# Macaron layer (FFN, paged attention, FFN) on 8 cores: a regrouped head stage and shorter routing chains

## The chip, the cores and the metric

One Trainium2 chip, all 8 cores, each on its own 1024 of the 8192 tokens. A core has TensorE (PE), VectorE (DVE), ScalarE (ACT), GpSimd (POOL) and SyncE (SP), each with its own instruction stream; they wait for one another through semaphores. The metric is the device time of one execution in microseconds, that of the slowest core.

## The reference, cut to what matters

```python
x = x + 0.5 * ffn(layernorm(x), A, B, Wr, br)
x = x + attn(layernorm(x), Wq, Wo, kv_cache, block_table)
x = x + 0.5 * ffn(layernorm(x), A, B, Wr, br)

def ffn(x, A, B, Wr, br):            # 8 experts of rank 16, all active
    scores = 8 * softmax(x @ Wr.T + br)
    low = einsum('bsd,hrd->bshr', x, A)
    return 2 * einsum('bshr,hor,bsh->bso', low, B, scores)

def attn(x, Wq, Wo, kv_cache, block_table):
    q = rope((x @ Wq) in 32 heads of 128)
    K, V = gathered blocks: 8 kv heads, 8192 keys of 128, each for 4 query heads
    return softmax(q @ K.T / sqrt(128)) @ V @ Wo
```

x is (2, 4096, 4096) float32. There is no causal mask.

## The kernel before, in words

A core holds its tokens as two halves of CH = 512 tokens ("u" counts query jobs, "f" FFN passes: f = 0 and 2 are the first and last FFN of half 0, f = 1 and 3 those of half 1). Everything is kept transposed: a tile is 128 of the 4096 features by 512 tokens, DT = 32 tiles make x. The LayerNorm isn't applied ahead of a product; the sums of x and of its squares are made by TensorE (`stat4`), and the mean and the reciprocal deviation RS are put in afterwards.

The work has three stages.

**Head** (functions `head` of each engine). SP loads x of half 0 in 8 pieces of 1 MB, straight as float32. POOL loads, casting to bf16, the router weights WRX, the four quarters of A ("at"), B ("bt", 2 pieces into BT), and weight quarters of the query projection (`load_w`, 1024 columns of bf16 each, 256 KB, in a ring WR of NQ = 6 slots). ACT casts each tile of x to bf16 (L832), DVE squares it (L1024), PE multiplies it with A (L498) and adds the statistics (`stat4`, L477). Then comes the routing chain, a row of short steps on 128x512 tiles that wait for one another: ACT copies the sums (L834, into STS); PE spreads mean, mean square and logits over the partitions with float32 matmuls (L509 to L511); `chain_mean` copies the mean (L800); `chain_var` squares it and subtracts (L952, L955); `chain_rstd` makes RS by Ln and Exp (L804, L806); `chain_logit` (L960, L962); `chain_exp` (L810); PE sums over the experts (L513); `chain_denom` inverts by Ln and Exp (L814, L816); `chain_low` makes the weighted low-rank tile LOWP in four DVE steps (L967 to L972); PE makes the mean of the output from BBAR, the mean of B's rows, which DVE has made with a reduction over all of BT (L1026 to L1032); `chain_shift` makes M1 (L978 to L982). Then a loop over the 32 output tiles: PE makes a tile of the FFN's output (L524, L527), DVE adds x and writes it to RA (L1039), ACT squares it (L847), and PE, four tiles behind, multiplies it with Wq for both of the first two query heads (L537) and adds the squares every fourth tile. At the end ACT copies the sums, and `rotate` (L871 to L873) brings the query sums and their swapped halves to one buffer QE, `chain_norm` makes RS, `tables` (L988, L989) multiplies the rotary table TAB with RS, and `rope` (L999, L1004) makes QT, for u = 0 and then for u = 1 in the same buffer.

**Main loop**, 2048 ticks T (32 head pairs n of 64 key tiles): PE makes scores (L558, L559) two ticks ahead, ACT their exponentials (L861), DVE adds them up (L1057), PE the contexts (L573, L576). Between these the timetable `timetable()` gives PE further jobs by tick: query projections of later heads (L685), the output projection of half 0, and the FFNs of f = 1 and f = 2 with their chains. The first of those, query job u = 2, begins at tick 0 with weight quarter 12; quarter 18 is first used at tick 35.

**Tail**: the output projection of half 1 (L731), the routing chain of f = 3 (same functions), and 32 output tiles (L760, L1116, stores by SP).

What sets the order of the transfers: POOL's stream is one list. In the head it is WRX, quarters 0 to 3, BT, quarters 4 and 5, a wait for all of x, quarters 6 to 9, the keys and values of the first kv head in 8 pieces each (`load_kv`; quarters 10 and 11 after the second), quarters 12 to 17, then x of half 1 into RB (4 pieces of 1 MB in bf16). `load_w(w)` waits until quarter w - 6 has been used (sWr >= w - 5), and whatever stands behind it in the list waits too. WSRC says what each quarter holds, `q_count` after how many quarters a query is complete.

## Time and profile before

| | |
|---|---|
| three runs | 3153.6, 3156.88, 3269.28 us; median 3156.88 us |
| profiled execution | 3153.5 us |
| its span, slowest core (core 2) | 3151.9 us; the other cores 3137.2 to 3151.6 us |
| busy share of the span | PE 94%, ACT 76%, DVE 75%, POOL 11% |
| mean granted clock of TensorE | 0.983 to 0.986 |

The span is from a core's first to its last instruction. A matmul's duration overlaps that of the next: of back-to-back matmuls of 512 columns one begins every 0.22 us at the full clock and every 0.43 us at the half one. All times in the text are counted from the start of the span.

### The profile page before, as it was taken

The numbers are of one execution on the slowest core, as the hardware profiler recorded it, in microseconds if no ns is written. First come the engines' busy times: TensorE is split into PE (matmuls) and PEld (weight loads), VectorE is DVE, ScalarE is ACT, GpSimd is POOL, SyncE is SP. The second block draws the span as 40 slices with busy tenths as digits, with TensorE's granted clock in tenths as the row PEclk, the third lists the DMA queues.
The fourth block names the chain that finished last, engine by engine and source line by source line (L and its number), as shares of the span: only waits on it lengthen the run. The fifth ranks groups of instructions, "written<-read, shape, count | busy, mean of one in ns | idle before, by whom it ended". The sixth has DMA issues, their size and how long they took to land.

```text
span 3151.9 us, 52478 instructions; the slowest of 8 cores (3137.2 to 3151.9 us)
## 1 busy us (share of the span) xinstructions
PE 2953.4 (94%) x14321; PEld 1242.8 (39%) x14608; DVE 2368.7 (75%) x2220; ACT 2400.3 (76%) x2407; POOL 350.8 (11%) x668
## 2 busy tenths in 40 slices
PE   3899999999999999999999999999999899997997
PEld 1343433433333343433444444444444334433442
DVE  3688887888667778989788888888889777871003
ACT  3699988988878899999777777777778789882111
POOL 1111110101010101010111112121111201000000
PEclk9999999999999999999999999999999999998998
DMA  8844442535352435353877869687686925446443
GB/s 180 137 64 74 68 81 42 87 59 103 77 104 59 78 54 91 55 94 70 143 146 133 146 129 172 129 145 150 123 155 129 162 39 85 135 156 223 144 134 134
DMA packets 159635, 353.80 MB, mean 112 GB/s; under 512 B 18816, under 2 KB 18944, under 8 KB 152064
## 3 DMA queue, kind: packets, MB, share of 16 engines
q0 software_dynamic: 95616, 181.71, 40.3%
q1 hardware_dynamic: 63312, 167.94, 16.3%
q8 instruction: 136, 2.23, 0.3%
q14 instruction: 139, 1.14, 0.1%
q10 hardware_dynamic: 432, 0.79, 0.1%
HBM read 456.92 MB, written 58.85 MB: 164 GB/s over the span
## 4 chain that ended last, share of the span: by engine, by line
PE 68%; ACT 11%; issue 8%; DMA 6%; DVE 5%; ACTq 0%; SPq 0%; DVEq 0%; another core or an unknown queue 0%; POOL 0%; POOLq 0%
PE px L685 17%; PE ps L558 10%; ACT P L861 10%; PE pca L573 10%; PE ps L559 9%; PE pcb L576 9%; PE ps L731 7%; DMA QE<-QE 3%; DVE ACC L1057 3%; PE px L595 1%; PE px L585 1%; DMA RC<-x 1%; DMA WR<-wq 1%; DVE QE L999 1%; PE px L477 1%
## 5 line engine op out<-in xcount | busy, mean ns | idle before, releaser
L861 ACT ACTIVATE P<-ps,COL 128x1024 bf16<-128x1024 f32 x2048 | 2226.0, 1113 | 394.6 <-PE ps L559 284.5
L1057 DVE TENSOR_TENSOR ACC<-ACC,P 128x1024 f32<-128x1024 f32 x1669 | 1950.5, 1220 | 238.1 <-ACT P L861 222.9
L558 PE MATMUL ps<-QT,KT 128*128 128x512 bf16 x2008 | 763.5, 380 | 70.3 <-ACT P L861 55.3
L559 PE MATMUL ps<-QT,KT 128*128 128x512 bf16 x2013 | 765.6, 380 | 3.5 <-issue 0.8
L573 PE MATMUL pca<-P,VT 128*128 128x512 bf16 x2002 | 763.5, 381 | 4.0 <-issue 1.3
L576 PE MATMUL pcb<-P,VT 128*128 128x512 bf16 x1990 | 756.8, 380 | 5.8 <-issue 3.7
L558 PEld LDWEIGHTS ps<-QT,KT 128*128 128x128 bf16 x2048 | 199.4, 97 | 460.1 <-issue 311.2
L685 PE MATMUL px<-RA,WR 128*128 128x512 bf16 x938 | 310.3, 380 | 3.6 <-DVE M L982 2.5
L685 PE MATMUL px<-RB,WR 128*128 128x512 bf16 x1026 | 307.4, 382 | 5.6 <-DMA WR<-wq 2.7
L1159 POOL DMA_DIRECT2D WR<-wq x256 | 135.4, 529 | 1534.9 <-PE px L685 1288.7
L573 PEld LDWEIGHTS pca<-P,VT 128*128 128x128 bf16 x2048 | 199.9, 98 | 252.2 <-issue 19.9
L685 PE MATMUL px<-RC,WR 128*128 128x512 bf16 x1031 | 296.6, 379 | 1.1 <-issue 0.2
L576 PEld LDWEIGHTS pcb<-P,VT 128*128 128x128 bf16 x2048 | 200.8, 98 | 216.6 <-issue 8.2
L559 PEld LDWEIGHTS ps<-QT,KT 128*128 128x128 bf16 x2048 | 200.1, 98 | 163.0 <-issue 3.0
L1053 DVE TENSOR_TENSOR ACC<-P 128x1024 f32<-128x1024 bf16 x64 | 78.3, 1224 | 105.6 <-ACT P L861 105.5
L685 PEld LDWEIGHTS px<-RB,WR 128*128 128x128 bf16 x1056 | 102.9, 98 | 134.7 <-issue 14.9
L685 PEld LDWEIGHTS px<-RC,WR 128*128 128x128 bf16 x1056 | 103.2, 98 | 125.2 <-issue 1.1
L999 DVE TENSOR_TENSOR QE<-QE,TAB 128x1024 f32<-128x1024 f32 x64 | 78.3, 1223 | 88.9 <-DMA QE<-QE 86.7
L685 PEld LDWEIGHTS px<-RA,WR 128*128 128x128 bf16 x960 | 93.6, 98 | 121.3 <-issue 10.7
L731 PE MATMUL ps<-RA,KT 128*128 128x512 bf16 x502 | 115.6, 386 | 12.8 <-DVE RA L1062 12.2
L1159 POOL DMA_DIRECT2D WR<-wo x128 | 67.5, 528 | 493.5 <-PE px L685 390.7
L731 PE MATMUL ps<-RA,VT 128*128 128x512 bf16 x502 | 112.4, 379 | 0.5
(170 smaller groups left out, 1170.9 us busy)
## 6 DMA issues: line engine op xcount, KB each, us to landing
WR<-wq POOLq DMA_DIRECT2D x256, 256.0 KB, 4.7
KT<-kt POOLq DMA_DIRECT2D x128, 256.0 KB, 6.7
VT<-vt POOLq DMA_DIRECT2D x128, 256.0 KB, 6.3
WR<-wo POOLq DMA_DIRECT2D x128, 256.0 KB, 5.5
wob<-WR SPq DMA_DIRECT2D x128, 256.0 KB, 7.0
LBC<-linv SPq DMA_DIRECT2D x32, 512.0 KB, 6.1
XST<-x SPq DMA_DIRECT2D x64, 256.0 KB, 5.5
KT<-wob SPq DMA_DIRECT2D x16, 1024.0 KB, 5.5
```

Source lines behind the costliest of these rows:

```text
L477: mm = t.matmul(bank[32 * q:32 * q + 32, :], wt, mv, start=first, stop=last)
L558: t.matmul(PS[T % 2][:, 0:512], k, tile(QT, q), start=True, stop=True)
L559: t.matmul(PS[T % 2][:, 512:1024], k, tile(QT, q + 1), start=True, stop=True).then_inc(sS, 1)
L573: t.matmul(pca[:, :], v, P[:, p:p + 512], start=(j == 0), stop=(j == NK - 1))
L576: t.matmul(pcb[:, :], v, P[:, p + 512:p + 1024], start=(j == 0), stop=(j == NK - 1)).then_inc(sC, 1)
L685: mm = t.matmul(px[:, :], wq(w, m % 8), mv, start=(s == 0), stop=(m == DT - 1))
L731: mm = t.matmul(SB4[i % 4], TWT[i % 4][:, j * 128:(j + 1) * 128], tile(RA, j), start=False, stop=(j == DT - 1))
L861: a.activation(P[:, p:p + 1024], PS[T % 2][:, :], AF.Exp, bias=SHC, scale=ISQ).then_inc(sExp, 1)
L999: own(v.tensor_tensor(QE[:, :], QE[:, :], TAB[:, :], ALU.mult))
L1053: v.tensor_tensor(acc, tile(P, (T - 1) % NP, 1024), p, ALU.add).then_inc(sAdd, 1)
L1057: v.tensor_tensor(acc, acc, p, ALU.add).then_inc(sAdd, 1)
L1159: g.dma_start(WR[:, s:s + 1024], src[:, k * 1024:(k + 1) * 1024]).then_inc(sW[w % NQ], 16)
```

## The change

The edits, all but the chain functions in the head:

1. BT, quarters 4 and 5 and the rotary table are no longer loaded before or beside x: POOL waits for all of x, and loads then B in a second layout ("btt", into P), BT, and the quarters from 4 on. ACT issues TAB's load after its casts.
2. The row sums of A that DVE needs as NSA and NSW are made on PE between the tiles, not ahead of them.
3. The mean of B's rows comes from 32 one-column matmuls over btt, in place of DVE's reduction.
4. The chains (all four passes): the square of the mean is made by ACT from PSUM (`chain_mean`); the logit's first step doesn't wait for RS; `chain_low` is split, so that its products with RS are made before the softmax is done, and only one multiplication stands behind it (`chain_weigh`). STS and GT change roles.
5. In the head the shift is accumulated by PE on top of the mean (`pca`, start by SELM, stop by BBAR), so `chain_shift` has one step fewer for f = 0.
6. The two query heads aren't made side by side: e = 0 follows the output tiles, e = 1 starts nine tiles later and has 19 of its tiles left when the output tiles are done, the last 11 of them behind the matmul of the statistics. The quarters are loaded in that order (HEADQ).
7. The first two queries are rotated with the plain table, each in a buffer of its own (QE, CST), and multiplied with RS at the end; `tables(0)` comes after them.

```diff
-for _k in range(4):
-    WSRC += [("q", 0, _k), ("q", 1, _k)]
+HEADQ = [(0, 0), (0, 1), (1, 0), (0, 2), (0, 3), (1, 1), (1, 2), (1, 3)]
+WSRC += [("q", e, k) for e, k in HEADQ]
...
-    return QUARTER[("q", u)] + 4 if u >= 2 else 11 + u
+    return QUARTER[("q", u)] + 4 if u >= 2 else (9, 12)[u]
...
                 for i in range(DT):
+                    if i % 8 == 0:
+                        t.wait_ge(sW[i // 8], 16)
+                        for k in range(i, i + 8):
+                            mm = t.matmul(pca[:, 0:1], wq(i // 8, k % 8), ONE[:, 0:1],
+                                          start=(k == 0), stop=(k == DT - 1))
...
                 t.matmul(SB4[1], SELE, STS, start=True, stop=True).then_inc(sE2, 1)
+                t.wait_ge(sColV, 2)
+                t.matmul(pca[:, :], SELM, STS, start=True, stop=False)
                 t.matmul(SB4[2], SELL, STS, start=True, stop=True).then_inc(sLgt, 1)
                 t.wait_ge(sEx, 1)
                 t.matmul(SB4[3], OO[:, :], M1[:, :], start=True, stop=True).then_inc(sDen, 1)
+                for i in range(DT):
+                    if i % 16 == 0:
+                        t.wait_ge(sBTt[i // 16], 16)
+                    mm = t.matmul(pcb[:, 16:17], tile(P, i, 128), ONE[:, 0:1],
+                                  start=(i == 0), stop=(i == DT - 1))
+                mm.then_inc(sBS, 1)
...
+                for i in range(DT):
+                    if i >= 4:
+                        t.wait_ge(sOA, i - 3)
+                    if i % 16 == 0:
+                        t.wait_ge(sBTl[i // 16], 16)
+                    t.matmul(SB4[i % 4], tile(BT, i, 128), low_of(0), start=True, stop=False)
...
+                    if i >= 4:
+                        query(0, i - 4)
+                    if i >= 13 and i % 3 != 0:
+                        query(1, k1)
+                        k1 += 1
+                    if i >= 9 and i % 4 == 1:
+                        squared(i - 6)
+                for k in range(DT - 4, DT):
                     t.wait_ge(sOA, k + 1)
+                    query(0, k)
+                squared(DT - 5)
+                for k in range(k1, k1 + 3):
+                    query(1, k)
+                squared(DT - 1)
+                for k in range(k1 + 3, k1 + 8):
+                    query(1, k)
                 t.wait_ge(sSts, 2)
                 t.matmul(pca[:, :], SELQ, STS, start=True, stop=True).then_inc(sEq, 1)
+                for k in range(k1 + 8, DT):
+                    query(1, k)
...
                 a.wait_ge(sMean, f + 1)
+                a.activation(GT, bank, AF.Square).then_inc(sMsq, 1)
                 a.activation(MF, bank, AF.Copy).then_inc(sMuv, 1)
...
             def chain_logit(f, bank):
+                v.wait_ge(sMuv, f + 1)
                 v.wait_ge(sLgt, f + 1)
+                own(v.scalar_tensor_tensor(STS, MF, NSW, bank, ALU.mult, ALU.add))
+                wait_own()
                 v.wait_ge(sRst, {0: 1, 1: 3, 2: 5, 3: 6}[f])
-                own(v.scalar_tensor_tensor(GT, MF, NSW, bank, ALU.mult, ALU.add))
-                wait_own()
-                v.tensor_tensor(GT, GT, RS[:, :], ALU.mult).then_inc(sLgv, 1)
+                v.tensor_tensor(STS, STS, RS[:, :], ALU.mult).then_inc(sLgv, 1)
...
-                v.wait_ge(sNrmA, f + 1)
-                own(v.tensor_tensor(GT, M1[:, :], GT, ALU.mult))
+                own(v.scalar_tensor_tensor(GT, MF, NSA, bank, ALU.mult, ALU.add))
                 wait_own()
                 own(v.tensor_tensor(GT, GT, RS[:, :], ALU.mult))
-                own(v.scalar_tensor_tensor(STS, MF, NSA, bank, ALU.mult, ALU.add))
+
+            def chain_weigh(f):
+
                 wait_own()
+                v.wait_ge(sEx, f + 1)
+                own(v.tensor_tensor(GT, GT, M1[:, :], ALU.mult))
+                wait_own()
+                v.wait_ge(sNrmA, f + 1)
                 v.tensor_tensor(low_of(f), STS, GT, ALU.mult).then_inc(sLowp, 1)
...
+                v.wait_ge(sTabL, 16)
+                for u in range(2):
+                    b = QH[u]
+                    v.wait_ge(sHs, 2 * (u + 1))
+                    v.tensor_tensor(b[:, 0:CH], PX[u][:, :], TAB[:, 0:CH], ALU.mult).then_inc(sRot, 1)
+                    own(v.tensor_tensor(b[:, CH:2 * CH], b[:, CH:2 * CH], TAB[:, CH:2 * CH], ALU.mult))
+                    wait_own()
+                    v.wait_ge(sRot, u + 1)
+                    own(v.tensor_tensor(b[:, 0:CH], b[:, 0:CH], b[:, CH:2 * CH], ALU.add))
+                    wait_own()
+                    v.wait_ge(sRst, 2)
+                    v.tensor_tensor(tile(QT, u), b[:, 0:CH], RS[:, :], ALU.mult).then_inc(sQT, 1)
                 tables(0)
-                rope(0)
-                rope(1)
...
             for w in range(4):
                 load_w(w)
+            for k in range(8):
+                g.wait_ge(sX[k], 16)
+            for k in range(2):
+                g.dma_start(P[:, k * 2048:(k + 1) * 2048],
+                            btt_d[:, k * 2048:(k + 1) * 2048]).then_inc(sBTt[k], 16)
             for k in range(2):
                 g.dma_start(BT[:, k * 2048:(k + 1) * 2048],
-                            bt_d[:, k * 2048:(k + 1) * 2048]).then_inc(sBTl, 16)
+                            bt_d[:, k * 2048:(k + 1) * 2048]).then_inc(sBTl[k], 16)
             for w in range(4, NQ):
                 load_w(w)
-            for k in range(8):
-                g.wait_ge(sX[k], 16)
```

## Rows read from the trace of the kernel before

**Rows 1.** Page: queues (packets, MB, share), exponentials (count, us, mean ns), issues.

```profile
q0 software_dynamic: 95616, 181.71, 40.3%
q1 hardware_dynamic: 63312, 167.94, 16.3%
...
L861 ACT ACTIVATE P<-ps,COL 128x1024 bf16<-128x1024 f32 x2048 | 2226.0, 1113 | 394.6 <-PE ps L559 284.5
...
WR<-wq POOLq DMA_DIRECT2D x256, 256.0 KB, 4.7
```

**Rows 2.** Chain of waits in order of time: start, us, what; its longest piece.

```profile
4.24 31.96 DMA RC<-x
```

**Rows 3.** Timeline, PE and ACT: start us, us, what, idle time before and its releaser.

```profile
35.73 0.35 PE L485 MATMUL pca<-ONE,WR 128*128 128x1 bf16 x8 [3.99 <-DMA WR<-at]
...
42.81 2.19 ACT L832 ACTIVATE RA<-RC 128x512 bf16<-128x512 f32 x4 [4.33 <-DMA RC<-x]
...
48.94 2.19 ACT L832 ACTIVATE RA<-RC 128x512 bf16<-128x512 f32 x4 [3.94 <-DMA RC<-x]
...
54.02 0.60 ACT L834 ACTIVATE XST<-px 128x512 f32<-128x512 f32 x1 [2.89 <-PE px L477]
```

**Rows 4.** Landing of BT's two loads, us from issue (issued at 4.3 and 4.8).

```profile
DMA to landing us min/median/max: 37.8/40.7/43.6
```

**Rows 5.** Windows of 10 us: busy by engine, then PEclk, DMA share, GB/s.

```profile
50.00:60.00 10.00, 6.72 (x35) 2.02 (x34) 8.93 (x14) 2.43 (x6) 3.67 (x7) 1.00 0.95 107
60.00:70.00 10.00, 1.17 (x2) 0.31 (x3) 4.18 (x6) 3.19 (x5) 0.00 (x0) 0.63 0.66 112
...
110.00:120.00 10.00, 1.92 (x5) 0.53 (x6) 4.92 (x6) 3.09 (x5) 0.00 (x0) 0.52 1.08 168
```

**Rows 6.** Timeline, DVE, the routing chain of the head.

```profile
52.97 4.41 DVE L1026 TENSOR_REDUCE COL<-BT 128x1 f32<-128x4096 bf16 x1
...
59.11 0.69 DVE L955 TENSOR_TENSOR XST<-ps,XST 128x512 f32<-128x512 f32 x1 [0.17 <-DVE XST L952]
...
61.45 0.75 DVE L960 SCALAR_TENSOR_TENSOR XST<-XST,COL,ps 128x512 f32<-128x512 f32 x1 [1.65 <-ACT RS L806]
...
68.31 0.69 DVE L972 TENSOR_TENSOR LOWP<-XST 128x512 bf16<-128x512 f32 x1
```

**Rows 7.** Timeline, PE and ACT in the same chain.

```profile
54.76 1.10 PE L509 MATMUL ps<-XST,SEL 128*128 128x512 f32 x2 [0.85 <-ACT XST L834]
...
63.09 0.72 ACT L810 ACTIVATE M<-XST,COL 128x512 bf16<-128x512 f32 x1 [1.75 <-DVE XST L962]
...
65.32 0.63 ACT L816 ACTIVATE XST<-XST 128x512 f32<-128x512 f32 x1
```

**Rows 8.** Timeline, the first output tile (PE) and the last (DVE).

```profile
72.28 0.58 PE L527 MATMUL ps<-M,NEG 128*128 128x512 bf16 x1 [2.34 <-DVE M L982]
...
102.34 0.69 DVE L1039 TENSOR_TENSOR RA<-ps,RC 128x512 bf16<-128x512 f32 x1 [0.17 <-PE ps L527]
```

**Rows 9.** Timeline, ACT, the copy of the second sums at the head's end.

```profile
105.94 0.60 ACT L849 ACTIVATE XST<-pcb 128x512 f32<-128x512 f32 x1 [0.65 <-PE pcb L477]
```

**Rows 10.** Timeline, PE, first scores and first query matmul of the main loop.

```profile
117.58 0.59 PE L558 MATMUL ps<-QT,KT 128*128 128x512 bf16 x1 [9.80 <-DVE QT L1004]
...
120.75 0.63 PE L685 MATMUL px<-RA,WR 128*128 128x512 bf16 x1
```

**Rows 11.** DMA issues from 129 to 130 us: load of quarter 18.

```profile
WR<-wq POOLq DMA_DIRECT2D x1, 256.0 KB, 21.1
```

**Rows 12.** Timeline, DVE, the tail's chain and its first output tiles.

```profile
3116.55 0.69 DVE L955 TENSOR_TENSOR XST<-pcb,XST 128x512 f32<-128x512 f32 x1 [0.32 <-PE pcb L751]
3118.88 0.75 DVE L960 SCALAR_TENSOR_TENSOR XST<-XST,COL,ps 128x512 f32<-128x512 f32 x1 [1.64 <-ACT RS L806]
...
3125.74 0.69 DVE L972 TENSOR_TENSOR LOWP<-XST 128x512 bf16<-128x512 f32 x1
3127.27 9.66 DVE L1116 TENSOR_TENSOR RB<-ps,RB 128x512 f32<-128x512 f32 x16 [0.84 <-PE ps L760]
```

More of the change, by code:

```diff
@@ L379, in build_program @@
         sCn = [sem(f"sCn{k}") for k in range(3)]
-        sBTl, sWRX = sem("sBTl"), sem("sWRX")
+        sBTl = [sem(f"sBTl{k}") for k in range(2)]
+        sBTt = [sem(f"sBTt{k}") for k in range(2)]
+        sWRX, sMsq, sBS = sem("sWRX"), sem("sMsq"), sem("sBS")
         sXB = [sem(f"sXB{k}") for k in range(4)]
@@ L481, in head @@
                 t.wait_ge(sMem, 1)
-                for k in range(4):
-                    t.wait_ge(sW[k], 16)
-                    for i in range(8 * k, 8 * k + 8):
-                        t.matmul(pca[:, 0:1], wq(k, i % 8), ONE[:, 0:1],
-                                 start=(i == 0), stop=(i == DT - 1))
                 t.wait_ge(sWRX, 16)
@@ L507, in head @@
                               i == 1, i == DT - 1).then_inc(sStA, 1)
+                    if i == 12:
+                        t.wait_ge(sCn[0], 16)
+                        t.wait_ge(sColV, 1)
+                        t.matmul(pcb[:, 8:9], SELL[0:32, :], WCS[0:32, :],
+                                 start=True, stop=True).then_inc(sCol, 1)
                 t.wait_ge(sSts, 1)
@@ new lines, in head, with query @@
+                t.matmul(pca[:, :], BBAR[:, :], low_of(0), start=False, stop=True).then_inc(sShf, 1)
+                def query(e, k):
+                    w = 4 + HEADQ.index((e, k // 8))
+                    if k % 8 == 0:
+                        t.wait_ge(sW[w % NQ], 16 * (w // NQ + 1))
+                    mm = t.matmul(PX[e][:, :], wq(w, k % 8), tile(RA, k),
+                                  start=(k == 0), stop=(k == DT - 1))
+                    if k % 8 == 7:
+                        mm.then_inc(sWr, 1)
@@ new lines, in squared @@
+                def squared(k):
+                    t.wait_ge(sSqA2, k + 1)
+                    stat4(pcb, [(ONE[:, :], sqa(k - 3 + q)) for q in range(4)],
+                          k == 3, k == DT - 1).then_inc(sStA, 1)
+                k1 = 0
+                for i in range(DT):
[4 more added lines that the diff above has]
+                    t.matmul(SB4[i % 4], tile(BT, i, 128), low_of(0), start=True, stop=False)
+                    if i == 0:
+                        t.wait_ge(sM1, 1)
+                    t.matmul(SB4[i % 4], NEG[:, :], M1[:, :],
+                             start=False, stop=True).then_inc(sOutA, 1)
+                    if i >= 4:
[5 more added lines that the diff above has]
+                        squared(i - 6)
@@ L977, in chain_shift @@
                 v.wait_ge(sDen, f + 1)
+                if f == 0:
+                    own(v.tensor_copy(M1[:, :], bank))
+                    wait_own()
+                    v.tensor_tensor(M1[64:128, :], bank[64:128, :], M1[64:128, :],
+                                    ALU.subtract).then_inc(sM1, 1)
+                    return
                 own(v.tensor_tensor(MF, bank, MF, ALU.add))
@@ L1035, in head @@
                 chain_low(0, px0[:, :])
+                own(v.memset(BBAR[:, :], 1.0))
+                chain_weigh(0)
+                v.wait_ge(sBS, 1)
+                own(v.tensor_scalar(BBC, pcb[:, 16:17], 1.0 / D, None, ALU.mult))
+                wait_own()
+                v.tensor_scalar(BBAR[:, :], BBAR[:, :], BBC, None, ALU.mult).then_inc(sColV, 1)
                 chain_shift(0, pca[:, :])
```

100 lines of the change are left out of this document (35 added, 65 removed).

## The prediction

> **What bounds the kernel now.** I read the page first, for the queues; then the chain of waits; then the timeline of the first 150 us and of the last 60 by engine; then windows over the same stretches. The page's queues give prices of transfers. q0, POOL's casting loads, moved 181.71 MB in 40.3% of 3151.9 us, which is 1270 us, so 143 GB/s: a unit of 256 KB costs 1.83 us of all engines. q1, SP's plain loads, moved 167.94 MB in 514 us, 327 GB/s: 1 MB of x costs 3.2 us [rows 1]. The chain of waits opens with a single piece, 31.96 us of waiting for x [rows 2]: the head is bound by transfers until x has landed, then by a row of short steps in line, then by PE's loop. The main loop from 117.58 on is paced by PE and ACT and depends on nothing in absolute time, so what the head saves is saved at the end, unless a load that it needs comes late. The main loop isn't changed but for two chains. So the sum is one over seven stretches.
>
> **The change part by part.**
>
> *Arrival of x.* The last two pieces are taken up at 42.81 and 48.94 us [rows 3], 6.1 us apart, twice the 3.2 that one costs alone, and in just that time BT's halves land (42.1 and 48.4 us [rows 4]). Two workings. By what is taken away ahead of 48.94: BT, 4 units, and a bit of quarter 4, together 4.3 x 1.7 = 7.3 us (between the 1.83 of rows 1 and a faster unit), and TAB, 0.52 MB at 327 GB/s, 1.6 us: x lands at 40.0. By turns: A's last quarter had landed at 35.7 [rows 3] and now lands about 1.5 us earlier, 34.2; 2.15 pieces of x are then open, at 3.1 us each: 40.9. I take 40.5, a gain of 8.4. Bounds: at worst x is held up by something that isn't the engines, and only TAB's 1.6 us come back; at best 10.
>
> The Trainium skill (DMA: Bandwidth & Descriptors, section on queues, rings and completion order) says that each DMA engine takes turns between the queues that have work, a packet at a time. By that rule taking work away early changes little and only an empty second queue gives x its full pace; this is the working by turns, 40.9 instead of 40.0.
>
> *From the last piece to the copy of the sums.* 48.94 to 54.02, 5.1 us now [rows 3], since DVE's squares lag: PE began with x only when A's last quarter was there, 35.7 us [rows 3]. With the sums of A's rows spread between the tiles PE follows x, and what is left is four casts of 0.55, one square, and the last pair's matmuls: 4.0 us. Gain 1.1 (bounds 0 and 1.6).
>
> *Chain to LOWP.* Now from 54.02 to 69.00 (68.31 + 0.69), 15.0 us [rows 3, 6]. Counted from the copy's start, s: PE's float32 matmul of the mean begins at s + 0.74 and each of them takes 0.86 to 0.93 at the full clock [rows 7]; ACT's square ends at s + 2.5, the mean square's matmul at s + 2.7; the subtraction runs at s + 2.8 instead of s + 5.1 (59.11 [rows 6]). The reduction of 4.41 us [rows 6] costs the path only some 1.6 us of these 2.3, since it began before the chain; the rest is the squaring, 0.69 and its wait. RS is ready at s + 5.0. The logit matmul now stands behind one more of 0.86, ends at s + 4.3, and the logit's first step at s + 5.15; the second begins at s + 5.3, so M1's exponential at s + 6.1 instead of s + 9.1 (63.09 [rows 7]): gain 3.0. From there Exp, sum over experts, Ln, Exp take 2.9 (65.95 - 63.09 [rows 7]) in both; then one step of 0.69 instead of four that lasted until 69.00, LOWP's own beginning 2.36 after ACT was done instead of 0.1: gain 2.2. DVE has its three early steps (0.75, 0.69, 0.69) inside those 2.9 us. LOWP is done at s + 9.8: gain 5.2.
>
> *LOWP to the first output tile.* The mean of B's rows now needs btt: issued when x is there, 2.9 us of latency (4.7 less 1.8 [rows 1]), 4 units: landed at 10.2 us after x. PE reaches these matmuls 11.0 after x (4.0, and 7.0 of the chain): hidden, by 0.8 us. But the two short DVE steps that make BBAR stand behind LOWP, 0.7 us, which just eats what the dropped step of chain_shift gives (0.8): gain 0.1. The first output tile is then at x + 16.9, that is 57.4 instead of 72.28 [rows 8]. BT's first half lands at x + 13.8 (needed at 16.4), quarter 4 at x + 19.1 (needed at 20.1): hidden, but closely.
>
> *Output loop.* 72.28 to 103.03, 30.75 us [rows 8], at 0.86 us a tile (four matmuls) and 0.43 more every fourth. PE's count is the same after the change, but work moves behind the loop. Tiles 0 to 3: 3.4 us. Tiles 4 to 12: three matmuls, 0.65 each (DVE does an add in 9.66/16 = 0.60 [rows 12], so it follows): 5.8. Tiles 13 to 31: 3 x 19 + 13 = 70 matmuls of 0.216, 15.1. Six sums of squares, 2.6. With the last add 27.4 us: gain 3.4 (bounds 2 and 5).
>
> *End of the head.* From the last add (103.03) to the first scores 14.55 us [rows 8, 10]; the second sums are copied 2.9 after the add [rows 9]. After, from the last add z: the last sums wait for four squares that can start only behind the sums before them, so the copy is at z + 3.95, 1.0 later; swapped halves of query 0 to z + 5.8; the statistic's matmul behind five query matmuls, RS at z + 7.6; the last 11 query matmuls to z + 8.3; swapped halves of query 1 to z + 9.6; then on DVE two products, an add, a product with RS: QT at z + 12.6. Scores at z + 12.7: gain 1.8 (bounds 0 and 4). The tables' two steps, 1.3 us of DVE, move behind; DVE's first add waits for tick 1's exponentials, 3 us later, so this is hidden. TAB, now asked for when the casts are done, has over 40 us to land.
>
> Sum of the head: 8.4 + 1.1 + 5.2 + 0.1 + 3.4 + 1.8 = 20.0; first scores at 97.6.
>
> *First ticks.* Here cover gets thin. Behind x POOL's list is now one train: btt 4 units, BT 4, quarters 4 to 9, four of keys and values, quarters 10 and 11, twelve of keys and values, quarter 12: 33 units. At 1.8 it brings quarter 12 at x + 2.9 + 59.4 = x + 62.3. PE wants it 3.2 us after the first scores (120.75 against 117.58 [rows 10]), at x + 60.2. So 2.1 us of stall. Quarter 11 must also wait until quarter 5 is used (tile 19 of the loop, x + 32), and the twelve loads of keys and values stand behind it in POOL's list; the train reaches them at x + 35, so this costs nothing. Against the stall: before, PE came out of a gap of 9.8 us at half clock (0.52 in 110 to 120 us [rows 5, 10]); now the gap is 4.4 us. Net I put a loss of 1.5 (bounds: gain 2, loss 8). Quarter 18 is behind x of half 1 (16 units): it landed at 150.4 (129.3 + 21.1 [rows 11]); tick 35 lies 2.2 + 35 x 1.13 = 41.8 us behind the first scores (an exponential takes 1.11 [rows 1]), then at 159.4, now at x + 98.9 and with the stall x + 101. 39 units at 1.8 and x of half 1 at 1.56 (168 GB/s in 110 to 120 us [rows 5]) bring it at x + 98.1: hidden.
>
> *Clock.* PE now works in bursts while x lands. In the trace the granted clock fell to 0.63 where PE had 1.17 us of work in ten [rows 5]. Between 37 and 44 us PE has nearly unbroken work, so I expect the full clock in the chain, but should its float32 matmuls run at 1.2 GHz each takes 1.72, and the logit step comes 3.3 us later. I put a loss of 1.0.
>
> The Trainium skill (TensorE: Matmul & The Clock Gate, "What's actually happening") has the slow clock as the default which only activity lifts; by that rule, with the bursts counted as no activity, the whole 3.3 us would be lost and the sum would be 2.3 us smaller.
>
> *Chains in the main loop* (f = 1, 2): ACT has one step of 0.6 more each, DVE one less; ACT and DVE steps are laid out by tick with slack. Loss 0.5 (bounds: 2.5 lost, 1 gained).
>
> *Tail.* The subtraction there began at 3116.55, held by the matmul and not by the squaring [rows 12], so that step gives nothing. The logit's first step, 0.75 + 0.1 behind RS (3118.88 [rows 12]), goes: 0.85. Behind the softmax one step stands for four, as in the head: LOWP's last step begins 2.25 before 3125.74 [rows 12]. Gain 3.1 (bounds 2.3 and 3.5), straight at the end.
>
> Total: 20.0 - 1.5 - 1.0 - 0.5 + 3.1 = 20.1 us. The profiled execution took 3153.5 (its span 3151.9 and 1.6 around it), which gives 3133.4. The two close runs are 3153.6 and 3156.9, whose middle lies 1.7 above the profiled one: I forecast 3135.
>
> **The rivals.**
>
> A. *x lands hardly earlier.* If x's pace is set by memory that eight cores read at once, and not by the engines, 1.6 us come instead of 8.4: 6.8 less, 3142. For it: no row here shows x's pace with nothing beside it. Against: the pieces come 6.1 us apart just while BT lands [rows 3, 4], as engines shared by two would give.
>
> B. *The train behind x is late.* For it: from 50 to 60 us, right behind x, the loads ran at 107 GB/s with the engines 95% busy [rows 5], 2.45 us a unit. At a mean of 2.0 us, quarter 12 lands at x + 69, 8.8 late, and quarter 18 (39 units at 2.0, then 16 at 1.56) at x + 106, 7 late, which is no more: 6.7 us more than in my sum, and 2 us of waiting for btt in the chain: 3144. Against: 1.83 over the whole run [rows 1] and 1.6 in the stretch of 110 to 120 (168 GB/s [rows 5]).
>
> C. *The same train, so late that the kernel is slower.* If 2.45 us a unit holds throughout, PE stalls for quarter 12 at x + 84 (24 late) and again for quarter 18, 55 units behind x, at x + 137.7 against 98.9: 38.8 us lost in all where 1.5 are counted, 37 on top of 3135: 3172. It outweighs the gain from 2.14 us a unit on (2.9 + 55 x 2.14 - 98.9 = 21.7, against 20.1 + 1.5). Against it: 112 GB/s with 66% busy in the next ten us is already 1.5 us a unit [rows 5].
>
> D. *The change doesn't shorten the chains*: other waits (the logit matmul behind the added one, half clock) take the place of the removed ones. Head chain and tail then give 3 instead of 8.3: 3140.
>
> **How the numbers follow.** Forecast 0.66 (its own range 3126 to 3143); A 0.12; B 0.10; D 0.08; C 0.02; better than all of it, with x at 38.5 and a warm start, 0.02. A to D's times but C's lie inside 3124 to 3150, which I give as range. A measurement of this kernel can tell about 2% from no change, 63 us here; even the sum of all best bounds (some 35 us) isn't that. Faster by over 2%: 0.01; within 2%: 0.97; slower by over 2%, which would need C and more: 0.02.
>
> **What would show it.** In the profile after: the last casts (L832 before) start near 40.5 us with the pieces 3 us apart; the copy of the sums near 44.5; LOWP near 54; first output tile near 57.4; last add near 85; first scores near 97.6; ACT has no wait beside PE's sums longer than 3 us in the chain; the first L685 matmul waits about 2 us for a load of WR; the tail's LOWP is 3.1 us sooner after its copy of the sums. Wrong: x beyond 45 us (A); PE waiting for WR or KT more than 5 us before tick 40 (B, C); first scores past 103; the main loop (first scores to tail) longer by more than 5 us.

## The result, and the profile after

Measured side by side with the kernel before, the changed kernel takes 3145.56 us (median; lowest 3135.16), the kernel before 3158.68. The ratio is 0.9952, with a 95% interval from 0.9937 to 0.9968: some 15 us less (10 to 20), which against the 2% bound is no change. Some executions of every kernel had a lower granted clock on cores of one die or of both (in the profiled one here cores 6 and 7, from before 70 us on): the medians count them, the ratios don't, the means below leave such cores out, and five of the experiments have no ratio for lack of enough others. I read core 2, the core whose rows stand ahead of the prediction, and means over cores 0 to 5 (before: over all eight).

Spans of the changed kernel, by core:

```profile
core 1: 3122.0 us, clock 0.984
core 2: 3132.8 us, clock 0.983
core 3: 3120.0 us, clock 0.985
...
core 5: 3138.2 us, clock 0.982
core 6: 3163.9 us, clock 0.971
```

The head on ACT: the last pieces of x, the copy of the sums, the steps of the chain (start, us, line, what, idle time before and its releaser):

```profile
36.44 2.19 ACT L865 ACTIVATE RA<-RC 128x512 bf16<-128x512 f32 x4 [2.76 <-DMA RC<-x]
39.46 2.19 ACT L865 ACTIVATE RA<-RC 128x512 bf16<-128x512 f32 x4 [0.84 <-DMA RC<-x]
41.91 0.63 ACT L865 ACTIVATE RA<-RC 128x512 bf16<-128x512 f32 x1 [0.26 <-DMA RC<-x]
...
45.35 0.60 ACT L868 ACTIVATE XST<-px 128x512 f32<-128x512 f32 x1 [1.25 <-PE px L481]
47.28 0.60 ACT L833 ACTIVATE XST<-ps 128x512 f32<-128x512 f32 x1 [1.34 <-PE ps L516]
```

And on DVE, from the subtraction to LOWP, then the first add and the last:

```profile
48.15 0.69 DVE L989 TENSOR_TENSOR XST<-ps,XST 128x512 f32<-128x512 f32 x1 [3.46 <-PE ps L517]
...
54.56 0.69 DVE L1012 TENSOR_TENSOR LOWP<-XST 128x512 bf16<-128x512 f32 x1 [0.60 <-ACT XST L850]
...
59.35 0.69 DVE L1085 TENSOR_TENSOR RA<-ps,RB 128x512 bf16<-128x512 f32 x1 [1.27 <-PE ps L558]
...
86.51 1.34 DVE L1085 TENSOR_TENSOR RA<-ps,RC 128x512 bf16<-128x512 f32 x2 [0.61 <-PE ps L558]
```

Against [rows 3, 6, 8]: the last piece of x at 41.91 instead of 48.94 and 2.5 us behind the one before it instead of 6.1; LOWP done at 55.25, 9.9 us after the copy's start instead of 15.0; the last add starts at 87.2 (the second of that pair) instead of 102.34. Then PE and ACT at the first scores:

```profile
100.64 0.59 PE L591 MATMUL ps<-QT,KT 128*128 128x512 bf16 x1 [4.68 <-DVE QT L1097]
...
108.44 0.58 PE L718 MATMUL px<-RA,WR 128*128 128x512 bf16 x1 [4.42 <-DMA WR<-wq]
```

```profile
104.12 1.11 ACT L895 ACTIVATE P<-ps,COL 128x1024 bf16<-128x1024 f32 x1 [0.25 <-PE ps L592]
110.83 1.11 ACT L895 ACTIVATE P<-ps,COL 128x1024 bf16<-128x1024 f32 x1 [5.60 <-PE ps L592]
```

The scores come 16.9 us sooner than [rows 10], but the first projection matmul on quarter 12 now waits 4.42 us for its weights and ACT's fourth exponential 5.60. POOL's list says why:

```profile
70.08 0.54 POOL L1217 DMA_DIRECT2D WR<-wq  x1 [20.32 <-PE px L538]
77.00 0.53 POOL L1217 DMA_DIRECT2D WR<-wq  x1 [6.38 <-PE px L538]
77.52 0.54 POOL L1224 DMA_DIRECT2D KT<-kt  x1
...
83.77 1.17 POOL L1217 DMA_DIRECT2D WR<-wq  x2
```

Windows of the same core (busy by engine, then PEclk, DMA share, GB/s):

```profile
35.00:40.00 5.00, 2.94 (x16) 0.61 (x14) 1.77 (x5) 2.73 (x6) 0.00 (x0) 0.84 0.97 365
...
75.00:80.00 5.00, 5.00 (x30) 2.10 (x27) 3.51 (x6) 3.56 (x7) 3.00 (x6) 1.00 0.64 91
...
105.00:110.00 5.00, 1.56 (x4) 0.58 (x5) 1.42 (x2) 0.23 (x1) 0.00 (x0) 0.50 1.12 178
```

Quarter 11 goes into the buffer of quarter 5, which the loop has used only at tile 19 (before, with another order of the quarters, at tile 11). POOL stands there until 77.00; the twelve loads of keys and values and quarter 12 stand behind it. The engines have a hole (0.64 busy, 91 GB/s in 75 to 80 us); after it the thirteen loads behind quarter 11 need until 108.4 us, 31.4 us from quarter 11's issue. Before, quarter 11 was issued at 84.1 and quarter 12 had landed at 115.9, 31.8 us later.

Means of each stretch, in us, from every core's timeline (by starts; LOWP and the last add by their ends, the first output tile by its add):

| stretch | before | after | change | forecast |
|---|---|---|---|---|
| start to last piece of x | 49.5 | 40.8 | -8.7 | -8.4 |
| to copy of the sums | 4.9 | 3.8 | -1.1 | -1.1 |
| to LOWP | 15.0 | 9.7 | -5.3 | -5.2 |
| to first output tile | 4.0 | 3.9 | -0.1 | -0.1 |
| output loop | 30.2 | 27.9 | -2.2 | -3.4 |
| to first exponential | 15.7 | 13.9 | -1.8 | -1.8 |
| to tick 5 | 7.4 | 11.6 | +4.2 | +1.5, clock +1.0 |
| tail: copy of the sums to LOWP | 13.7 | 10.8 | -2.9 | -3.1 |
| all the rest | | | +1.0 | +0.5 |
| span | 3145.5 | 3128.7 | -16.8 | -20.1 |

Tick n is dated by the start of its exponential (tick 5: the sixth). The two kernels run at the same pace between ticks 5 and 60 (64.7 and 64.8 us), and at tick 500 the changed one is 16.1 us ahead (719.9 against 736.0), after 14.9 at tick 5: what this head saves isn't lost later. The slowest of these cores went from 3151.9 to 3138.2, 13.7 less, near the 15 of the ratio.

### The profile page after: what moved, and what is told of

Read it like the earlier page. It is cut to its first block, busy times and chain, and to the rows that moved or that the text cites. A ratio compares the mean times of both kernels' runs of the same rounds, so it can differ in the third digit from the quotient of the medians.

```text
span 3163.9 us, 52819 instructions; the slowest of 8 cores (3120.0 to 3163.9 us)
## 1 busy us (share of the span) xinstructions
PE 3017.5 (95%) x14642; PEld 1250.7 (40%) x14642; DVE 2368.5 (75%) x2218; ACT 2403.1 (76%) x2409; POOL 351.8 (11%) x670
## 4 chain that ended last, share of the span: by engine, by line
PE 69%; ACT 11%; DMA 8%; issue 7%; DVE 4%; ACTq 0%; SPq 0%; POOL 0%; DVEq 0%; POOLq 0%
PE px L718 17%; PE ps L591 11%; ACT P L895 10%; PE pca L606 10%; PE ps L592 10%; PE pcb L609 9%; PE ps L764 7%; DMA QE<-QE 3%; DVE ACC L1113 3%; DMA WR<-wq 2%; DMA RC<-x 1%; PE px L628 1%; PE px L618 1%; DMA linv<-INV 1%; DVE QE L1042 1%
## 5 line engine op out<-in xcount | busy, mean ns | idle before, releaser
L591 PE MATMUL ps<-QT,KT 128*128 128x512 bf16 x2048 | 785.1, 383 | 58.1 <-ACT P L895 51.0
L606 PE MATMUL pca<-P,VT 128*128 128x512 bf16 x2048 | 787.8, 385 | 0.8 <-ACT CST L915 0.8
L609 PE MATMUL pcb<-P,VT 128*128 128x512 bf16 x2048 | 785.4, 383 | 0.1
L592 PE MATMUL ps<-QT,KT 128*128 128x512 bf16 x2048 | 785.4, 384 | 0.0
L718 PE MATMUL px<-RA,WR 128*128 128x512 bf16 x960 | 325.1, 390 | 5.5 <-DMA WR<-wq 2.7
L718 PEld LDWEIGHTS px<-RB,WR 128*128 128x128 bf16 x1056 | 102.4, 98 | 135.5 <-issue 15.2
L718 PEld LDWEIGHTS px<-RA,WR 128*128 128x128 bf16 x960 | 95.1, 99 | 130.2 <-issue 33.4
L764 PE MATMUL ps<-RA,KT 128*128 128x512 bf16 x512 | 116.7, 387 | 12.1 <-DVE RA L1118 12.1
```

Of the source, the lines that this page charges most:

```text
L591: t.matmul(PS[T % 2][:, 0:512], k, tile(QT, q), start=True, stop=True)
L592: t.matmul(PS[T % 2][:, 512:1024], k, tile(QT, q + 1), start=True, stop=True).then_inc(sS, 1)
L606: t.matmul(pca[:, :], v, P[:, p:p + 512], start=(j == 0), stop=(j == NK - 1))
L609: t.matmul(pcb[:, :], v, P[:, p + 512:p + 1024], start=(j == 0), stop=(j == NK - 1)).then_inc(sC, 1)
L718: mm = t.matmul(px[:, :], wq(w, m % 8), mv, start=(s == 0), stop=(m == DT - 1))
L764: mm = t.matmul(SB4[i % 4], TWT[i % 4][:, j * 128:(j + 1) * 128], tile(RA, j), start=False, stop=(j == DT - 1))
```

## The experiments

Their numbers are means over the cores that kept the usual clock, by starts, unless a core is named. "After" is the changed kernel, to which each experiment makes its edit; from the reordered list on, each kernel keeps the edits of the one before it.

### The order of the loads alone

```diff
+            for k in range(2):
+                g.dma_start(BT[:, k * 2048:(k + 1) * 2048],
+                            bt_d[:, k * 2048:(k + 1) * 2048]).then_inc(sBTl[k], 16)
+            for w in range(4, NQ):
+                load_w(w)
             for k in range(8):
                 g.wait_ge(sX[k], 16)
...
-            for k in range(2):
-                g.dma_start(BT[:, k * 2048:(k + 1) * 2048],
-                            bt_d[:, k * 2048:(k + 1) * 2048]).then_inc(sBTl[k], 16)
-            for w in range(4, NQ):
-                load_w(w)
```

BT and quarters 4 and 5 are asked for ahead of x again, btt behind it, and TAB with the small constants.

> The changed kernel, with BT, quarters 4 and 5 and the rotary table asked for ahead of x again (btt stays behind x). Theory, that the load of quarter 12 is what the start of the main loop waits for, and that moving loads behind x only moves them within one train: the last piece of x at 49 us instead of 41.9 (core 2), first scores at 107.5 instead of 100.6, but no wait for quarter 12, so that the sixth exponential (tick 5) starts at 116.5 instead of 115.2; the whole +1 to +2 us. Rival, that the earlier x is a gain of its own: tick 5 and the whole +7 us.

Measured (cores 0 to 3): x at 48.8, first exponential 110.5, tick 5 at 122.6, 10.9 us later than after, and tick 500 at 733.6, 13.7 later. So moving these loads behind x is a gain of its own, beyond what even the rival gave it. Two things are in it. The wait for quarter 12 stayed, though the train behind x was six units shorter:

```profile
PE px L718 <- DMA WR<-wq: 5.1, 1, 5.1
```

So the train's length doesn't set it: quarter 12 hangs on quarter 11, and that on tile 19. And the chain took 12.6 us instead of 9.7. Core 2 (the wait above too), ACT, then windows:

```profile
52.82 0.60 ACT L868 ACTIVATE XST<-px 128x512 f32<-128x512 f32 x1 [1.95 <-PE px L481]
55.70 0.60 ACT L833 ACTIVATE XST<-ps 128x512 f32<-128x512 f32 x1 [2.29 <-PE ps L516]
```

```profile
50.00:55.00 5.00, 3.80 (x13) 1.27 (x14) 1.28 (x3) 1.47 (x3) 4.07 (x9) 0.50 1.02 134
55.00:60.00 5.00, 4.89 (x7) 1.59 (x5) 0.69 (x1) 2.44 (x4) 0.35 (x1) 0.61 1.02 142
```

The granted clock was 0.50 and PE's float32 matmuls took twice as long: 2.88 us from copy to square instead of 1.93. So x 8.0 us later, and 2.9 through the clock; what the loop and the waits differ by cancels.

### Parts of the change undone

*The chains.* The mean's square on DVE, the logit in two steps, four steps behind the softmax:

```diff
+                own(v.tensor_tensor(GT, MF, MF, ALU.mult))
...
+                v.wait_ge(sNrmA, f + 1)
+                own(v.tensor_tensor(GT, M1[:, :], GT, ALU.mult))
                 wait_own()
                 own(v.tensor_tensor(GT, GT, RS[:, :], ALU.mult))
+                own(v.scalar_tensor_tensor(STS, MF, NSA, bank, ALU.mult, ALU.add))
```

> The changed kernel with the chain functions of before (square of the mean on DVE, logit step behind RS, four DVE steps behind the softmax), all else as changed. Theory (each step taken out of the line counts in full where the chain is exposed): from the copy of the sums to LOWP 5.2 us longer in the head (15.0 instead of 9.8), first scores 5 later, tail's copy of the sums to LOWP 3.1 longer; the whole +8 us. Rival, that the head's part is hidden behind the load of quarter 12: the whole +4 us, the 4.4 us wait for the quarter gone.

Measured: ratio 0.9957 (0.9941 to 0.9973), head chain 13.4 (+3.7), tail chain 13.9 (+3.1), first exponential 102.4 (+2.4), tick 5 at 114.4 (+2.7), mean span 3134.6 (+5.9). Between the two expectations. The 5.2 that I had for the head's chain held the reduction's 1.6 as well, which this kernel doesn't bring back; without it 3.6 is left, and 3.7 came. Of that the loop swallowed 1.1: begun later, it waited less for BT and quarter 4 (26.8 us instead of 27.9).

*The reduction on DVE again*, behind LOWP, in place of btt and its matmuls:

```diff
-                own(v.tensor_scalar(BBC, pcb[:, 16:17], 1.0 / D, None, ALU.mult))
...
+                own(v.reduce_sum(BBC, BT[:, :], mybir.AxisListType.X))
+                wait_own()
+                own(v.tensor_scalar(BBC, BBC, 1.0 / D, None, ALU.mult))
```

> The changed kernel without btt: DVE makes the mean of B's rows with its reduction over BT, placed behind LOWP. Theory (the reduction is in line there, but the 4 units that the loads behind x are shorter take away the waits for BT and quarter 4): the first output tile 3.5 to 4.4 us later, first exponential 2.5 to 3.5 later, quarter 12 waited for as before since POOL's list hangs on tile 19, the whole +3 us. Rival, that the loads behind x bound the start: quarter 12 lands 7 us earlier, tick 5 not later than 111.7, the whole no longer.

This kernel and the next two have no ratio: their mean granted clock was 0.89 to 0.94. But up to 110 us their windows show the same two levels as the changed kernel's, so the heads are read, as means over all eight cores, and what follows isn't. DVE of core 2:

```profile
54.55 0.69 DVE L1006 TENSOR_TENSOR LOWP<-XST 128x512 bf16<-128x512 f32 x1 [0.60 <-ACT XST L844]
55.16 4.41 DVE L1074 TENSOR_REDUCE COL<-BT 128x1 f32<-128x4096 bf16 x1
```

LOWP to first tile took 8.2 us instead of 3.7 to 4.7, the loop about 26.7, tick 5 came 74.2 us behind x instead of 70.9 (+3.3). So B in a second layout buys 4.3 us of chain, and some 3.3 of them are left at tick 5 (the cores of one execution spread there over 6 us and more, 67.3 to 75.6 after).

*The rotation of the first two queries as before*, scaled by RS ahead of it:

```diff
-                swap_halves(0)
+                rotate(0)
...
-                swap_halves(1)
+                rotate(1)
```

> The changed kernel with the first two queries rotated as before (table times RS first, one buffer, one query after the other). Theory (the later start is hidden behind the load of quarter 12): first exponential 2.6 us later, at 102.6, the wait for quarter 12 2.6 us shorter, tick 5 at 111.7 to 112, the whole within 1 us of the changed kernel. Rival, that the rotation counts in full: tick 5 and the whole +2.6 us.

The end of the head grew to 16.5 us on most cores (+2.6), and tick 5 was no later (70.2 us behind x against 70.9): the wait for quarter 12 shrank by as much (2.0 to 4.6 us between exponentials 2 and 3, instead of 3.8 to 7.5). In the changed kernel this part is paid for and then waited away.

*The two first queries side by side in the loop*, as before, instead of the second begun at tile 13:

```diff
-HEADQ = [(0, 0), (0, 1), (1, 0), (0, 2), (0, 3), (1, 1), (1, 2), (1, 3)]
+HEADQ = [(e, k) for k in range(4) for e in range(2)]
...
-                    if i >= 13 and i % 3 != 0:
-                        query(1, k1)
-                        k1 += 1
```

> The changed kernel with the two first queries side by side again as before (four tiles behind the output tiles, the quarters in that order), all else as changed. Theory (the stagger shortens the loop by 2.3 us but makes the end of the head longer by as much, and holds quarter 5 until tile 19, behind which POOL's list waits): loop 30.2 us instead of 27.9, from the last add to the first exponential 11.6 instead of 13.9, first exponential at 100.0 as in the changed kernel, no wait for quarter 12, tick 5 at 108, the whole 3.5 us shorter than the changed kernel. Rival, that the stagger is worth what it saves in the loop and at the end (5 us in the forecast): first exponential at 105, the whole no shorter.

The loop took 30.0 and 30.9 us on cores 3 and 4, but 33.4 to 35.3 on the other six: there PE waited 1.6 to 2.6 us for quarters, and on core 5 2.4 more for BT, with the granted clock at 0.50 until 70 us. The end took 12.1, and the wait for quarter 12 was gone (1.6 to 2.1 us between exponentials 2 and 3, as before). Tick 5 came 69.9 us behind x instead of 70.9 (67.3 and 66.9 on cores 3 and 4). So the stagger gives 2 us in the loop where the loads are in time and 5.4 in the mean (27.9 against 33.3), costs 1.8 at its end, and brings on the wait for quarter 12: at tick 5 it has gained nothing.

### POOL's list in the order in which it can go on

Quarters 10 to 12 stand in front of most of the keys and values, so that what the first ticks need isn't behind them:

```diff
-            for s in range(8):
+            for s, ws in ((0, ()), (1, ()), (2, (10, 11, 12)), (3, ()), (4, (13,)),
+                          (5, ()), (6, ()), (7, (14, 15, 16, 17))):
                 load_kv(0, s)
-                if s == 1:
-                    for w in range(NQ + 4, 12):
-                        load_w(w)
-            for w in range(12, NQ + 12):
-                load_w(w)
+                for w in ws:
+                    load_w(w)
```

> The changed kernel with another order of POOL's list behind x: keys and values 0 to 2, quarters 10, 11, 12, then keys and values 3, 4, quarter 13, the rest, quarters 14 to 17. Nothing is added or taken away. Theory (quarter 12 stands behind 12 loads of keys and values that themselves wait for quarter 11, which waits for tile 19 of the output loop): the 4.4 us wait of the first query matmul goes, tick 5 starts at 109.5 to 110.5 instead of 115.2, the whole is 5 us shorter. Rival, that the loads as a whole are too slow for the first ticks: another load (keys of a later tick or quarter 13) is waited for instead, and less than 2 us are gained by tick 60.

Measured: ratio 0.9926 (0.9908 to 0.9943). Exponential 3 comes 1.9 us behind exponential 2, as before the change, and tick 5 comes at 108.0 (-3.7), so the wait in the first ticks came from the list. ACT of core 1, whose first exponentials now run on:

```profile
102.02 2.12 ACT L895 ACTIVATE P<-ps,COL 128x1024 bf16<-128x1024 f32 x2 [4.33 <-PE ps L592]
104.38 1.11 ACT L895 ACTIVATE P<-ps,COL 128x1024 bf16<-128x1024 f32 x1 [0.25 <-PE ps L592]
105.72 2.19 ACT L895 ACTIVATE P<-ps,COL 128x1024 bf16<-128x1024 f32 x2 [0.22 <-PE ps L592]
```

But ticks 20 to 35 took 20.0 us instead of 18.8, up to 21.9 on a core, and at tick 60 only 2.5 of the 3.7 were left. The waits of core 1 in 125 to 225 us (us in all, times, longest):

```profile
DVE QE L1042 <- DMA QE<-QE: 5.5, 2, 5.2
```

The swapped halves of a query go through SP's queue, and while POOL's list brings x of half 1 they land later; DVE waits for them in its order, and ACT behind DVE.

### The same, with PE kept busy ahead of the first scores

```diff
                     query(1, k)
+                for k in range(18):
+                    t.matmul(SB4[3], tile(BT, k, 128), tile(RA, k), start=True, stop=True)
```

These 18 matmuls are additional; nothing reads their result.

> The same as e2_list_reordered, with 18 matmuls of 512 columns more on PE (into a bank that nobody reads) behind the last query matmul, where PE otherwise has nothing to do for 4.7 us. Theory (PE comes out of this gap at half clock, and the first ticks pay for it): scores start at the same time, matmuls of the first ticks at 0.22 us instead of 0.43, tick 5 2 us earlier than in e2_list_reordered, the whole 2 us shorter. Rival, that the first ticks wait for ACT and loads, not for PE: within 0.5 us of e2_list_reordered.

The granted clock stayed at 1.00 through the first ticks, and from the last add to tick 5 it took 19.5 us instead of 21.4. Core 2 with the list alone, then with the filler:

```profile
100.00:105.00 5.00, 3.94 (x9) 1.16 (x10) 2.62 (x4) 3.09 (x3) 0.00 (x0) 0.50 1.08 161
100.00:105.00 5.00, 4.93 (x24) 2.08 (x23) 4.58 (x5) 4.43 (x5) 0.00 (x0) 1.00 1.09 176
```

So the half clock behind a gap of 4 to 5 us costs 1.9 us here. The whole wasn't shorter: 0.9944 (0.9928 to 0.9959). The wait for the halves rose to 6.1 us on core 0, ticks 20 to 35 to 21.0.

### x of half 1 asked for later

```diff
-                if T == 2:
+                if T in (30, 36, 59, 65):
                     g.wait_ge(sOA, DT)
-                    for k in range(4):
+                    for k in ((30, 36, 59, 65).index(T),):
```

> e4_reordered_filled with the load of x of half 1 (4 pieces of 1 MB) moved from directly behind quarter 17 to ticks 30, 36, 59 and 65 of POOL's list. Theory (these pieces fill the engines while DVE waits for the halves of query 2 that SP's queue swaps, at ticks 28 to 33, and DVE's sums hold up the exponentials): the 6 us wait of DVE for that swap falls below 1 us, ticks 20 to 35 take 18.8 us as in the kernel before instead of 21, tick 60 starts at 170 us instead of 172.8, the whole 2.5 us shorter than e4_reordered_filled. Rival, that the main loop gives or takes this in any case: tick 60 2.5 us earlier, but the whole within 1 us.

This first measurement has no ratio (mean granted clock 0.90 to 0.94; ticks 20 to 35: 19.9) and decides nothing; the same kernel again:

> The kernel of e5_filled_half1_later once more, since TensorE's granted clock was near 0.9 in that whole session and hid the ticks in question. Same theory (ticks 20 to 35 take 18.8 us instead of 21 in e4_reordered_filled, DVE's wait for the swapped halves of query 2 below 1 us, tick 60 at 170 us, the whole 2.5 us shorter than e4_reordered_filled, which was 0.9944 of the kernel before: 0.9936), same rival (the main loop takes the 2.5 us back: 0.9944).

Ratio 0.9923 (0.9904 to 0.9943). Ticks 20 to 35 took 18.7 us on all cores: the wait for the halves is gone. Ticks 35 to 60 took up to 31.1 instead of 28.9, ticks 60 to 100 51.7 instead of 48.9, and tick 500 came at 723.0, later than after's 719.9, although tick 5 had been 7.0 us sooner. The mean span is that of the kernel with list and filler (3127.6 and 3127.7): the rival's case.

### Quarter 4 between BT's halves, TAB behind the chain

```diff
             for k in range(2):
                 g.dma_start(BT[:, k * 2048:(k + 1) * 2048],
                             bt_d[:, k * 2048:(k + 1) * 2048]).then_inc(sBTl[k], 16)
-            for w in range(4, NQ):
-                load_w(w)
+                load_w(4 + k)
```

> e9_half1_later_again with quarter 4 asked for between the two halves of BT, quarter 5 behind them, and the rotary table's load moved from behind the casts to behind the chain's last ACT step. Theory (behind x the loads come just too late, and 0.5 MB of table that nobody needs yet goes first): PE's waits for BT (up to 2.4 us) and for quarter 4 (1.4 to 2.2 us) go, the output loop takes 26.7 us on every core instead of 26.6 to 30.1, tick 5 and the whole 2 us earlier than in e9_half1_later_again. Rival, that the loop's spread is of another cause (PE's clock): less than 0.7 us.

> e10_train_trimmed without the 18 matmuls that fill PE's gap. Theory (the gap's half clock costs the first ticks 2.4 us, and with no load late behind them nothing gives it back): tick 5 and the whole 2.4 us later than e10_train_trimmed. Rival, that the filling is lost on the way: within 1 us of it.

(TAB's load moves from behind ACT's casts to behind `chain_denom`; the second kernel leaves out the 18 matmuls.) With the filler: loop 26.8, tick 5 at 103.1, tick 60 at 168.6, 7.9 us ahead of after; ratio 0.9925 (0.9899 to 0.9952). Without it: tick 5 at 105.9, tick 60 at 170.6, and the lowest ratio of all, 0.9917 (0.9899 to 0.9936): the 2.8 us that the filler gives at tick 5 aren't there in the whole. Core 4 of the filled one, 125 to 225 us:

```profile
DVE RC L1120 <- DMA LBC<-linv: 7.1, 1, 7.1
```

Now the broadcast of the first reciprocals, on SP's queue too, met the pieces of x that I had moved to ticks 59 and 65. The last kernel, with the filler, moves those to 84 and 90 (shown against the trimmed one):

```diff
-                if T in (30, 36, 59, 65):
+                if T in (30, 36, 84, 90):
```

> e10_train_trimmed with the last two pieces of x of half 1 at ticks 84 and 90 instead of 59 and 65. Theory (any 1 MB piece of POOL's list that is in flight when SP's queue moves something small on which DVE waits costs up to 7 us: at ticks 59 to 65 it is the broadcast for the normalization, waited for at tick 77): DVE's wait for LBC goes, ticks 60 to 100 take 49 us instead of 51.1, ticks 35 to 60 28.9 on every core, tick 100 starts at 217.5 instead of 219.7, and ticks 300 to 500, which took 255.9 with the pieces at 59 and 65 and 252 with the pieces at tick 2, tell whether that loss hangs on their place; the whole 2 us shorter than e10_train_trimmed (0.9925 of the kernel before: 0.9918). Rival, that the main loop takes back what it is given: tick 100 earlier, tick 500 at 719 as in all others.

Ratio 0.9932 (0.9911 to 0.9952). The wait for the broadcast fell to 3.0 us on that core, 1.9 or less on the others, and ticks 60 to 100 to 49.3 us. But tick 500 came at 719.0, as after:

| kernel | tick 5 | tick 60 | tick 100 | tick 500 | mean span |
|---|---|---|---|---|---|
| after | 111.7 | 176.5 | 225.4 | 719.9 | 3128.7 |
| list | 108.0 | 174.0 | 223.4 | 719.2 | 3125.7 |
| list, filler | 105.5 | 172.8 | 221.8 | 717.6 | 3127.7 |
| x at 59, 65 | 104.7 | 170.6 | 222.3 | 723.0 | 3127.6 |
| and trimmed | 103.1 | 168.6 | 219.7 | 718.7 | 3126.4 |
| trimmed, no filler | 105.9 | 170.6 | 221.8 | 720.3 | 3124.4 |
| x at 84, 90 | 103.5 | 169.8 | 219.1 | 719.0 | 3126.6 |

Up to 8.6 us are gained at tick 5, at most 2.3 of them are left at tick 500 and 4.3 at the end. The ratios' intervals overlap among the six kernels below "after", so the whole times don't rank them. The waits for the halves and the broadcast are part of what goes. The traces show two more.

Ticks 35 to 60 took 28.6 to 28.9 us wherever the granted clock was 1.00. In the four kernels with the filler that have a ratio it wasn't on two to eight of the cores, which took 29.7 to 31.2; in those with a ratio and without it, only on cores 6 and 7 after. Core 2 of the last kernel, then of the trimmed one without the filler, PE busy throughout:

```profile
152.00:157.00 5.00, 5.00 (x20) 2.07 (x19) 4.10 (x4) 3.60 (x4) 0.00 (x0) 0.81 0.86 160
152.00:157.00 5.00, 5.00 (x25) 2.29 (x24) 5.00 (x5) 4.39 (x4) 0.00 (x0) 1.00 1.00 142
```

So this is a lower clock and no wait; with one trace of each kernel, that the filler brings it on isn't shown.

Ticks 300 to 500 took 252.1 us after and 252.8 in the two list kernels, but 254.6 to 256.8 in the four with x of half 1 later, at 84 and 90 no less than at 59 and 65. The difference lies in ticks 460 to 470, 18.0 to 18.6 us in these four against 15.8 after, and, on eight cores in all, in ticks 480 to 490 (12.1 to 13.1 us instead of 10.8, granted clock 0.81 or 0.82 on the four of them that I read). In ticks 460 to 470 PE waits for a routing chain, and DVE in that chain now for the swapped halves of a query. Core 2 after, then core 3 of the last kernel, around these ticks:

```profile
PE px L718 <- DVE M L1028: 2.5, 1, 2.5
DMA to landing us min/median/max: 2.3/2.3/2.3
...
PE px L720 <- DVE M L1030: 4.5, 1, 4.5
DVE QE L1044 <- DMA QE<-QE: 2.0, 1, 2.0
DMA to landing us min/median/max: 5.9/6.4/6.8
```

On all eight cores of these four kernels a quarter's load of POOL's list is issued 0.3 us ahead of the swap, which lands in 4.7 to 7.0 us; after and in the two list kernels it is issued 1.7 us behind the swap, which lands in 2.2 to 2.6. It is the same meeting of bulk load and small transfer once more, hundreds of ticks on; why moving x shifts the list there stays open.

## Why the prediction came out as it did

3135 was forecast with 3124 to 3150; 3145.56 came, inside the range, and no change by the 2% bound. The forecast gain, 21.9 us against the median of the three runs ahead of the prediction, is just beyond the interval of the measured one (10 to 20). By mean spans 16.8 came for 20.1: the first ticks cost 2.7 more than forecast, the loop gave 1.2 less, the rest cost 0.5 more, and 1.0 set aside for the clock wasn't needed, which hid a part of the miss.

**Arrival of x.** -8.7 for -8.4; rival A (x no sooner) fell: in 35 to 40 us, with BT and the quarters gone, x moved at 365 GB/s, and in the first experiment, with them back, all transfers together at 253. Of the two workings the one by turns gave 40.9, the one by what is taken away 40.0; 40.8 came, but the spread over the cores (38.8 to 42.0) doesn't tell them apart.

The Trainium skill (DMA: Bandwidth & Descriptors, "Where 436 GB/s comes from") puts the memory's limit for one core near 358 GB/s; the 365 of this window lies 2% above it. A piece of x would take 2.9 us by that page, an estimate; 3.0 and 2.5 came, where I had 3.1 (and 3.2 by the profile's mean of 327).

**The chain, its two neighbours, the end of the head and the tail** came within 0.3 us of their terms, so rival D fell; with the chains alone undone 3.7 and 3.1 us come back. The clock in the chain stayed full (1.00 in 45 to 50 us), so the 1.0 set aside for it there wasn't lost. That it can be lost was shown with the old order of loads, where the whole 2.9 us were. By the Trainium skill (TensorE: Matmul & The Clock Gate, "What's actually happening") the slow clock is the default that only activity lifts: the first experiment agrees with it, and the changed kernel isn't against it, since PE was busy for 4.50 of the 5 us from 40 to 45 there, just ahead of the chain, and for 2.44 of those from 45 to 50 in the experiment.

**The output loop** gave 2.2 instead of 3.4. "Hidden, but closely" was said of BT's first half and of quarter 4; on core 2 PE waited 1.8 and 1.5 us for them, and the granted clock, counted as full, was 0.62 in 50 to 60 us and 0.86 in 60 to 70. Of the cores that waited for neither, 3 and 4 took 26.7 and 26.6, core 1 27.8. With quarter 4 sooner and TAB later the loop took 26.8.

**The first ticks are the term that failed in size:** 4.2 us lost where I had 1.5. The step was: "twelve loads of keys and values stand behind it in POOL's list; the train reaches them at x + 35, so this costs nothing". I had compared the release of quarter 5 with the train's place, and not with what was left to bring. On core 2 the release came at x + 35.1 (I had x + 32), when my sum had 27.2 us left until x + 62.3: from quarter 11's issue to quarter 12's landing it took 31.4 us (24.6 of them behind quarter 12's own issue), to x + 66.5, with the engines 64% busy in 75 to 80 us while the list stood. Before the change the same stretch was as long and ended 4.9 us ahead of its need [rows 10]. After it, quarter 5's release stands 10 us ahead of the last add instead of 18, since the loop is shorter and quarter 5 is used up at tile 19 instead of 11; with the queries side by side the wait is gone. The list in another order brings exponential 3 back to its place. My gain for a shorter gap at half clock didn't come either: the clock was 0.53 in 100 to 105 us and 0.50 in 105 to 110, about as in [rows 5]. With the list reordered, and no wait for quarter 12, it was still 0.50 in 100 to 105, so that wait isn't what kept it down; with the gap filled it was 1.00.

**Rivals B and C**: the train ran at 157 GB/s in 50 to 60 us and 159 in 60 to 70, 1.65 us a unit, not 2.0 or 2.45. B's symptom, PE waiting for WR before tick 40, was there (1.5 to 5.3 us by core, once beyond the 5 that I had given as a sign), by another cause: a blocked list and no slow transfer.

## What to carry to other kernels

When work is brought forward, read each in-order list of loads for the buffer that it waits on, and count from that release, not from the end of the train: issue, everything that stands behind it, landing. A gain in a head is worth what the next late load leaves of it; undo the parts one by one: of the five undone here (the order of the loads, the chains, the reduction, the rotation, the stagger) the last two had gained nothing at tick 5. And where bulk loads are moved, look at the small transfers of the other queues that an engine waits for in its order, also far behind the place of the change.

## What the runs showed of the hardware

The pace of x with nothing beside it, 365 GB/s, against 253 in all beside casting loads at about the same DMA share (0.97 and 1.05). Small transfers beside bulk ones: the swapped halves landed in 2.2 to 2.6 us where a load of POOL's list was issued behind them, in 4.7 to 7.0 where one was issued 0.3 us ahead of them (one core of each is shown above), and in up to 10.8 when x of half 1 was coming in (the list with the filler, core 0, issue to landing of four):

```profile
DMA to landing us min/median/max: 4.2/5.7/10.8
```

And a granted clock between the two levels on two cores of one die, from before 70 to about 250 us, while the other two had 1.00 from tick 5 on; it stood there with PE busy throughout, and gave ticks 5 to 20 at 20.7 us instead of 17.2. Core 6 after:

```profile
140.00:160.00 20.00, 20.00 (x85) 7.73 (x84) 14.22 (x13) 15.28 (x15) 1.05 (x2) 0.81 0.34 59
300.00:320.00 20.00, 19.73 (x100) 8.34 (x99) 17.76 (x17) 19.11 (x19) 1.05 (x2) 1.00 0.24 40
```
